# Hidden tiles on VectorE, small constant products on TensorE and early gate products in a four-layer kernel

### What does this kernel compute?

```python
x = x + xattn(layernorm(x), ctx)    # 1: 16 heads of 8, keys and values from ctx
x = x + ffn0(layernorm(x))          # 2: 8 experts of 176, top 2, and a shared expert
x = x + mlstm(layernorm(x), ctx)    # 3: 4 heads of 32, gated by decays
x = x + ffn1(layernorm(x))          # 4: 32 experts of 96, top 8, capacity 128

# 2, each expert:   h = silu((x @ w1 + b1) * (x @ w3 + b3));  h @ w2 + b2
# 3:  log_D = cs - cs.T + ig (below the diagonal);  D = exp(log_D - max)
#     C = (q @ k.T / sqrt(32)) * D;  C / normalizer @ v, then a norm of each head
# 4, each expert:   silu(x @ gate) * (x @ up) @ down, weighted sum over the 8
```

### What does the change do?

VectorE makes the hidden tile of all 52 expert tiles; ScalarE's addition of one and GpSimd's product are gone. The gate products of chunks 0, 1 and 2 are issued in steps 36, 38 and 46 of the loop instead of after it. Products of a constant matrix (128x128 by 128x256, bf16), whose results are never read, are added in the third and fourth layers: 40 before the transpose of the gates' row, 10 before each chunk's log-decay products, 10 before each chunk's outputs, and three times 40 around the logits and the ranks of the fourth layer. For that some waits change their order.

```diff
-        DVE_HIDDEN = FIRST + 11
         FILLERS, FIRST_FILLERS = 4, 24
+        MIX_FILLERS, GAP_FILLERS = 10, 40
+        GATES_AT = (36, 38, 46)
...
-            def hidden(n):
-                pool.wait_ge(act_ready, n + 1)
-                pool.wait_ge(zr_ready, n + 1)
-                if n >= 2:
-                    pool.wait_ge(h_used, n - 1)
-                pool.tensor_tensor(hT[:, n % 2, :], hact[:, n % 2, :], hbuf[:, n % 2, :],
-                                   ALU.mult).then_inc(h_ready, 1)
...
-                if 1 <= n <= DVE_HIDDEN:
-                    hidden(n - 1)
...
                 attend(*divmod(s, SLOTS))
-                if DVE_HIDDEN + 2 <= n:
-                    if n - 2 < EXPERT_TILES:
-                        hidden(n - 2)
+                if 2 <= n < EXPERT_TILES + 2:
+                    hidden(n - 2)
...
                 act.activation(hact[:, n % 2, :], zbuf[:, n % 2, :], ACT.Tanh, scale=0.5).then_inc(tanh_done, 1)
-                if n >= DVE_HIDDEN:
-                    return
-                act.wait_ge(tanh_done, n + 1)
-                act.activation(hact[:, n % 2, :], hact[:, n % 2, :], ACT.Copy, bias=1.0).then_inc(act_ready, 1)
...
+        def stay_busy(pe, bank, products):
+            ones_and_zeros = ident[:, :].bitcast(BF16)
+            for _ in range(products):
+                pe.matmul(ps[:, bank, 0:2 * P], ones_and_zeros[:, 0:P], ones_and_zeros, start=True, stop=True)
...
-                if n == STEPS + 1:
-                    for c in range(CHUNKS - 1):
-                        gate_products(c)
+                if n in GATES_AT:
+                    gate_products(GATES_AT.index(n))
...
         def gates_pe(pe):
+            stay_busy(pe, UP, GAP_FILLERS)
             pe.wait_ge(row_ready, 1)
...
             def log_d(c):
 
+                pe.wait_ge(dmat_taken, c + 1)
+                stay_busy(pe, 4, MIX_FILLERS)
                 pe.wait_ge(by_key_ready, c + 1)
-                pe.wait_ge(dmat_taken, c + 1)
...
             def outputs(c):
+                pe.wait_ge(h_read, c + 1)
+                stay_busy(pe, 6, MIX_FILLERS)
                 pe.wait_ge(vext_ready, c * 2 + 2)
                 pe.wait_ge(cmat_ready, c + 2)
-                pe.wait_ge(h_read, c + 1)
...
+            pe.wait_ge(dmat_taken, CHUNKS + 1)
+            stay_busy(pe, 4, GAP_FILLERS)
             logits_pe(pe, s, Dl, E1, w["gwT1"][:, :])
+            stay_busy(pe, 4, GAP_FILLERS)
             pe.wait_ge(slot_consts, 1)
             pe.wait_ge(mask_ready, 1)
...
+            stay_busy(pe, 4, GAP_FILLERS)
             pe.wait_ge(hots_ready, 1)
```

More of the change, by code:

```diff
@@ L278, in build @@
         up_ps0, gate_ps0, up_ready = sem("up_ps0"), sem("gate_ps0"), sem("up_ready")
-        z_ready, tanh_done, act_ready, zr_ready = sem("z_ready"), sem("tanh_done"), sem("act_ready"), sem("zr_ready")
+        z_ready, tanh_done, zr_ready = sem("z_ready"), sem("tanh_done"), sem("zr_ready")
         h_ready, h_used, yT_ready, y_turned = sem("h_ready"), sem("h_used"), sem("yT_ready"), sem("y_turned")
@@ L558, in hidden @@
                     dve.wait_ge(h_used, n - 1)
-                if n == DVE_HIDDEN:
-                    dve.wait_ge(h_ready, n)
                 dve.scalar_tensor_tensor(hT[:, n % 2, :], hact[:, n % 2, :], 1.0, hbuf[:, n % 2, :],
@@ L958, in gate_products @@
                           stop=True).then_inc(gates_ps, 1)
[L960 to L964, removed]
             def attend(c, q):
@@ L1009, in step @@
                 if n < 0:
-                    stay_busy(FILLERS)
+                    stay_busy(pe, DOWN, FILLERS)
                 if 0 <= n < EXPERT_TILES:
@@ L1015, in step @@
                 finish(s, n)
-            stay_busy(FIRST_FILLERS)
+            stay_busy(pe, DOWN, FIRST_FILLERS)
             ln_turn(A, 0)
-            stay_busy(FIRST_FILLERS)
+            stay_busy(pe, DOWN, FIRST_FILLERS)
             loaded_for(pe, "proj")
```

### What did one profiled run look like?

One profiled execution on the slowest core, in us unless ns is written; L12 is line 12 of the kernel. 1 busy time (PEld: TensorE's weight loads), 2 busy tenths in 40 slices (PEclk: granted clock), 3 DMA queues, 4 the chain that ended last, 5 costly groups with the idle time before them and its releaser, 6 DMA issues.

```text
span 517.4 us, 7329 instructions
## 1 busy us (share of the span) xinstructions
PE 344.4 (67%) x2618; PEld 232.9 (45%) x2618; DVE 275.6 (53%) x746; ACT 180.0 (35%) x317; POOL 199.4 (39%) x208
## 2 busy tenths in 40 slices
PE   5899998989879998898984587650812273444300
PEld 4566656555556555554631254350702163434200
DVE  8465866587486866787861124658586020101204
ACT  1456555665656655443532322200100030000000
POOL 4953323333213424201007002334000777888770
PEclk9999999999999999999998555555556585666755
DMA  6860021112111122368512000000201223333337
GB/s 193 321 219 2 1 84 43 47 56 46 39 64 40 41 65 47 84 236 235 170 29 86 6 1 1 0 2 0 81 1 22 62 50 47 46 49 46 30 35 243
DMA packets 28448, 37.13 MB, mean 72 GB/s; under 512 B 7798, under 2 KB 17366, under 8 KB 28156
## 3 DMA queue, kind: packets, MB, share of 16 engines
q1 hardware_dynamic: 20544, 29.77, 19.0%
q0 software_dynamic: 6144, 4.72, 6.3%
q10 hardware_dynamic: 1728, 2.23, 1.3%
HBM read 29.74 MB, written 6.84 MB: 71 GB/s over the span
## 4 chain that ended last, share of the span: by engine, by line
PE 21%; POOL 14%; DVE 12%; issue 6%; DMA 5%; ACT 2%; SPq 0%; ACTq 0%; DVEq 0%; POOLq 0%
POOL sums L1397 8%; POOL slots L1387 5%; PE ps L1199 4%; PE ps L941 3%; PE ps L1224 2%; PE ps L913 1%; PE ps L914 1%; PE ps L1050 1%; PE ps L915 1%; DMA sums_in<-sums 1%; PE ps L1202 1%; PE ps L1587 1%; DMA slots<-slot_rows,slot_row 1%; DVE hT L561 1%; DMA slot_rows<-gsel 1%
## 5 line engine op out<-in xcount | busy, mean ns | idle before, releaser
L417 POOL TENSOR_TENSOR hT<-hact,hbuf 128x512 f32<-128x512 f32 x32 | 42.2, 1319 | 102.1 <-ACT hact L684 90.4
L691 ACT ACTIVATE up_a<-ps,b_sb 128x512 f32<-128x512 f32 x52 | 35.8, 688 | 85.5 <-PE ps L915 85.5
L941 PE MATMUL ps<-hT,wexp_sb 128*128 128x512 f32 x104 | 55.3, 613 | 8.8 <-DVE hT L561 5.4
L913 PE MATMUL ps<-xh,wh 128*128 128x512 f32 x104 | 50.9, 489 | 2.3 <-DVE zbuf L551 2.3
L551 DVE SCALAR_TENSOR_TENSOR zbuf<-ps,b_sb,up_a 128x512 f32<-128x512 f32 x52 | 38.8, 747 | 25.3 <-ACT up_a L691 25.1
L1387 POOL DMA_INDIRECT slots<-slot_rows,slot_row x32 | 31.0, 968 | 43.3 <-issue 43.3
L1499 DVE TENSOR_TENSOR zbuf<-hact,ps 96x512 f32<-96x512 f32 x8 | 5.5, 684 | 71.8 <-PE ps L1587 71.8
L914 PE MATMUL ps<-xl,wh 128*128 128x512 f32 x104 | 41.2, 396 | 0.0
L915 PE MATMUL ps<-xh,wl 128*128 128x512 f32 x104 | 41.0, 394 | 0.0
L1578 PE MATMUL ps<-ident_sb,slots 128*128 128x128 f32 x32 | 8.0, 398 | 46.8 <-DMA slots<-slot_rows,slot_row 46.8
L367 POOL TENSOR_TENSOR ln_rstd<-ln_var,minus_half 128x4 f32<-128x4 f32 x12 | 13.1, 1094 | 56.8 <-DVE ln_var L362 56.7
(11 more groups left out here) (206 smaller groups left out, 763.8 us busy)
## 6 DMA issues: line engine op xcount, KB each, us to landing
wexp_sb<-in_wexp SPq DMA_DIRECT2D x8, 640.0 KB, 7.1
spread<-rw_rows SPq DMA_DIRECT2D x16, 256.0 KB, 3.4
wexp_sb<-in_wexp SPq DMA_DIRECT2D x1, 2496.0 KB, 10.4
sums<-zeros SPq DMA_DIRECT2D x2, 1088.0 KB, 6.4
spread<-rw_rows SPq DMA_DIRECT2D x8, 224.0 KB, 3.1
wl_raw<-in_wexp SPq DMA_DIRECT2D x1, 1664.0 KB, 7.4
spread<-rw_rows SPq DMA_DIRECT2D x8, 192.0 KB, 4.2
spread<-rw_rows SPq DMA_DIRECT2D x8, 160.0 KB, 3.5
```

The lines of the kernel that those rows point to most:

```text
L417: pool.tensor_tensor(hT[:, n % 2, :], hact[:, n % 2, :], hbuf[:, n % 2, :], ALU.mult).then_inc(h_ready, 1)
L691: act.activation(up_a[:, n % 2, :], ps[:, UP, :], ACT.Identity, bias=w["b1"][:, k:k + 1]).then_inc(up_ready, 1)
L913: pe.matmul(o, high, xh[:, cols], start=True, stop=False, skip_group_check=True)
L941: pe.matmul(ps[:, DOWN, :], w["wexp0"][:, k, 2 * P:3 * P], hT[:, n % 2, :], start=first, stop=final, skip_group_check=True).then_inc(h_use ...
```

### How fast was the old version?

| what | value |
|---|---|
| time, median of 3 runs | 521.22 us (521.09 to 523.27) |
| profiled execution: its own time, its span | 520.15 us, 517.4 us |
| TensorE busy | 344.4 us (67%) |
| VectorE busy | 275.6 us (53%) |
| ScalarE busy | 180.0 us (35%) |
| GpSimd busy | 199.4 us (39%) |
| mean granted TensorE clock | 0.801 |

### What did the forecast say?

TensorE was taken to set the expert loop's pace and to be busy in the third layer at a clock of 0.50. 521 us less 3 (loop) and 2 (third layer) gave 516 us, range 506 to 528.

### Faster or slower?

Slower: a run takes 1.2% more time than it did.

The changed kernel takes 528.91 us (median of 4 runs, 526.4 to 529.26), the kernel before 521.73 us in the runs beside it: a ratio of 1.0123, 95% interval 1.0084 to 1.0162. It is slower, by some 6.4 us. The profiled execution took 528.77 us with a span of 526.9 us, 9.5 us over the span before.

The account below looks back on a forecast made before the run.

Parts of the forecast that it names:

- The early gate products: Expert loop: three gate products issued early give back 2 us of the 5 us won there, net 3 us.
- The added products in the third layer: Third layer: ten products before log-decay and output products cost about 8 us if the clock stays low; 2 us won on average.
- if they raise it, the stage may return 10 to 12 us: Third layer: if the added products raise TensorE's clock, 10 to 12 us net come back; a rise in part judged likelier.
- strongest way to the other side: Clock falls back each round, added products are pure cost, VectorE stretches the expert loop: about 530 us; slower overall given 0.28.
- VectorE in the expert loop: Expert loop: VectorE takes 24 us more work but no longer waits 11.4 us for GpSimd's root; 5 us won.
- The batches of 40: Added constant products in batches of 40 lie in long waits and move little.

### Why was the prediction wrong?

It forecast 516 us where the kernel takes 528.9. The main cause of the slowdown is the early gate products: put into the kernel with VectorE's hidden tiles and nothing else, they took it from 518.5 to 525.0 us, 6.5 us. The products added to raise the clock cost another 3.6 us, and the hidden tiles on VectorE give 3.8 us. Taken one after another like this, the parts have to add up to the slowdown, some 6.4 us. In the other order the added products cost 2.4 us and the gate products 7.7, so the split between these two is known to about 1 us.

- **The early gate products: right sign, mis-sized.** The prediction saw that they leave a wait for the last layer norm behind the loop, and priced them at 2 us; they cost 6.5. The term that failed was the price inside the loop. TensorE sets the pace there, so what is put in costs about its own length: the down products started 3.1 us later after two of them and 2.0 us later after the third, 5.1 us in all. The kernel before shows this length in advance: six pairs of matmuls at about 0.86 us each on the chain behind its loop. Two us in all left less than half of this length, as if the loop had holes for the rest. It had next to none: from the down product of tile 34 to the last one the loop took 46.4 us in the three kernels without early gate products and 51.4 us in the three with them.
- **The clock behind the loop: not foreseen.** The products that were moved had kept TensorE busy through the wait. Without them it idles 4.5 us, the granted clock falls to 0.50, and the transposes and the last gate products take 1.12, 1.92 and 1.92 us, where they took 0.65, 1.05 and 1.02; the next stage starts 1.9 us later against the loop's end. The three kernels with early gate products take 25.6 to 25.8 us from the loop's last down product to the first log-decay product, the three without 23.7 to 23.9. The Trainium skill, in "TensorE: Matmul & The Clock Gate", section on the HAM clock gate, says that "the default state is throttled, and activity releases the throttle"; the trace agrees, with 0.88 as the mean over the idle 4.5 us and 0.50 after.
- **The added products in the third layer: wrong sign.** The sum counted 2 us won where 3.6 us were lost. Of "if they raise it, the stage may return 10 to 12 us" only the condition held. The clock did rise, to a mean of 0.62 over the stage, but where it was worth little: much of the full clock fell into waits for ScalarE and VectorE, and it was low again by the time most log-decay products ran. In the 4.8 us of one such wait it was 0.95 with TensorE busy for 1.26 us, and 0.50 in the 8.1 us of log-decay products behind it. Four batches on the path cost 8.6 us, and about 3.4 us came back: the outputs took 2.38 and 2.79 us in two rounds instead of 3.58, the first log-decay products of one round 0.69 instead of 1.21, and the first batch filled a wait of 0.5 us. The prediction's own price at a low clock, about 8 us, came near the 8.6 by luck: it went by 0.32 us a product and three batches, where a product took 0.21 us and four were on the path. Without the batches ahead of the outputs alone, the kernel took 523.4 us, 5.2 us less. The prediction named this as one half of its strongest way to the other side, 530 us, and gave it too little weight. That 530 is near the measured time is luck too: the other half, VectorE stretching the loop, did not happen, and the gate products, which this way did not count, made up for it.
- **VectorE in the expert loop: right sign, smaller.** 5 us were forecast; with that part alone the kernel was 3.8 us faster (2.4 to 5.2 by its interval), and the traces place 2.4 us of it in the loop. Where the rest would lie is open. VectorE's 11.4 us of waits for GpSimd's root vanished, as said. That VectorE would stretch the loop did not happen. Its hidden tiles came to 22.1 us more (36.1 instead of 14.0), close to the 24 forecast, but its busy time rose by only 12.0 us over the whole span, as other operations became shorter, half of z times the routing weight alone by 4.1 us: GpSimd's products no longer held that one up (below). In return TensorE's matmuls wait 10.7 us for hidden tiles where they waited 6.5.
- **The batches of 40: right.** They "move little": about 1 us won, by the traces.

### What carries over to other kernels?

Before a product is moved out of a wait, ask what the wait is for. If another engine's chain is as long, the move frees nothing; here it also took away the work during which TensorE's clock had stayed up, and in a loop without holes it cost its full length. Products added to raise the clock won something here, about 1 us, only in front of long waits; ahead of work that was ready they delayed it, and two batches per round of about 16 us did not hold the clock. A chain of three changes is worth timing part by part: one part was 3.8 us faster, and two hid it.

### What did the runs show of the hardware?

TensorE was busy 17.31 of 20 us at the start of the third layer, two batches of added products among it, and the clock still stayed at 0.50. It rose in that layer only in kernels with the added products; without them it was 0.50 throughout. In two kernels with the same batches it rose at different places: the outputs of the four chunks took 3.63, 2.42, 2.83 and 3.54 us in the changed kernel, and 2.55, 3.63, 2.76 and 3.50 us with the gate products late.

GpSimd's operations had lengthened VectorE's. In the kernel before, half of z times the routing weight took 786 ns on average over the loop; here is the same operation from 215 us on, where GpSimd no longer multiplied (busy us, mean ns | idle before):

```profile
L542 DVE SCALAR_TENSOR_TENSOR hbuf<-zbuf,spread 128x512 f32<-128x512 f32 x17 | 11.6, 683 | 0.0
```

After the change the mean is 693 ns over the whole loop, 4.1 us less over 44. The Trainium skill, in "SBUF — State Buffer", section "SBUF: two separate sides", says that VectorE operations with two SBUF inputs and GpSimd's that read SBUF share a pair of ports that one of them holds for a whole instruction; the trace agrees, as this instance in the kernel before shows (start, us):

```profile
150.75 1.28 POOL L417 TENSOR_TENSOR hT<-hact,hbuf 128x512 f32<-128x512 f32 x1 [4.43 <-ACT hact L684]
...
151.00 1.59 DVE L542 SCALAR_TENSOR_TENSOR hbuf<-zbuf,spread 128x512 f32<-128x512 f32 x1
```

VectorE's operation begins 0.25 us into GpSimd's product and ends 0.56 us after it, 1.59 us instead of 0.68.
